# A five-hop graph kernel: gate relayout in pieces, two PSUM blocks per copy, two one-hots in one VectorE operation

## The diff under test

The five gate relayout DMAs leave ScalarE; SyncE issues the same relayout in 62 pieces, one per loop turn of hop 1, and waits for them at the end of that hop. The three `by_start` copies move from ScalarE to SyncE, the first ahead of the wait for the other two fields. ScalarE copies two pairs' banks together, one operation for each of the two weights. The two weighted key one-hots come from one `scalar_tensor_tensor` whose first operand is the counting row, put in PSUM bank 6 once, and whose weights are broadcast from SBUF.

```diff
+        psum = ctx.enter_context(nc.psum_tensor("bank", [P, 8, 512], f32))
+        bank = [psum[:, b, :] for b in range(8)]
...
+            def lay_gates(i, g, n):
+                sp.dma_start(gate_d[:, bass.ds(i * (g * K) + n * K, g * K)].rearrange("p (g k) -> p g k", k=K),
+                             gate_nat[bass.ds(i * (g * GE) + n * GE, g * GE)].rearrange("(g p k) -> p g k", p=P, k=K)
+                             ).then_inc(gate_laid, 16)
...
+            sp.dma_start(by_start[:, 2, :], overlapping(w_nat)).then_inc(starts_copied, 16)
+            sp.wait_ge(nat_stored, 32)
+            for field, of in enumerate((key_nat, row_nat)):
+                sp.dma_start(by_start[:, field, :], overlapping(of)).then_inc(starts_copied, 16)
...
                             with sp.Fori(0, n) as i:
+                                if h == 1:
+                                    lay_gates(i, g, g0)
...
-            def keep_pair(i, k, n, j):
-                if j == 0:
+            def keep_pairs(i, k, n, j):
+                if j == 1:
                     act.wait_ge(a_stored[n % 2], i * (32 * k) + 64 * (n // 2 + 1))
                 act.wait_ge(built, i * (QUADS * k) + (BUILT_BEFORE[1] + QUADS * n + j + 1 + PRE_BUILT))
-                nc.scalar.copy(a_half[:, n % 2, :, :, 2 * j:2 * j + 2].rearrange("p w c t -> p w t c"),
-                               build[j % 4][:, 0:4 * NC].rearrange("p (w t c) -> p w t c", w=KINDS, t=2)).then_inc(a_there, 1)
+                two = psum[:, 2 + (j - 1) % 4:4 + (j - 1) % 4, 0:4 * NC].rearrange("p b (w t c) -> p w c b t", w=KINDS, t=2)
+                for w in range(KINDS):
+                    last = nc.scalar.copy(a_half[:, n % 2, w, :, 2 * j - 2:2 * j + 2].rearrange("p c (b t) -> p c b t", t=2),
+                                          two[:, w])
+                last.then_inc(a_there, 2)
...
-            act.wait_ge(nat_stored, 32)
-            for field, of in enumerate((key_nat, row_nat, w_nat)):
-                act.dma_start(by_start[:, field, :], overlapping(of)).then_inc(starts_copied, 16)
...
-                                            keep_pair(i, k, k0 + b, j)
+                                            if j % 2 == 1:
+                                                keep_pairs(i, k, k0 + b, j)
...
-                    act.wait_ge(gate_stored, 64 * (GSTEPS + 1))
-                    for u in range(5):
-                        part = slice(u * G // 5 * GE, (u + 1) * G // 5 * GE)
-                        act.dma_start(gate_d[:, u * G // 5 * K:(u + 1) * G // 5 * K].rearrange("p (g k) -> p g k", k=K),
-                                      gate_nat[part].rearrange("(g p k) -> p g k", p=P, k=K)).then_inc(gate_laid, 16)
...
-                nc.vector.tensor_scalar(to[:, P:P + KEYS], iota_row[:, :], field(0), field(2), ALU.is_equal, ALU.mult)
-                nc.vector.tensor_scalar(to[:, P + KEYS:P + 2 * KEYS], iota_row[:, :], field(0), field(3), ALU.is_equal, ALU.mult
-                                        ).then_inc(hot_ready, 1)
+                counting = bank[6][:, 0:KEYS].rearrange("p (o n) -> p o n", o=1).to_broadcast([P, KINDS, KEYS])
+                weights = rec[:, b, 2:4, w:w + 1].to_broadcast([P, KINDS, KEYS])
+                nc.vector.scalar_tensor_tensor(to[:, P:P + 2 * KEYS].rearrange("p (w n) -> p w n", w=KINDS), counting, field(0),
+                                               weights, ALU.is_equal, ALU.mult).then_inc(hot_ready, 1)
...
+                if h == 1:
+                    link(nc.vector.tensor_copy(bank[6][:, 0:KEYS], iota_row[:, :]))
```

More of the change, by code:

```diff
@@ L188, in gnn_kernel @@
         merged = hot[:, 4 * P:4 * P + D + 1]
-        bank = [ctx.enter_context(nc.psum_tensor(f"bank{b}", [P, 512], f32)) for b in range(8)]
+        psum = ctx.enter_context(nc.psum_tensor("bank", [P, 8, 512], f32))
+        bank = [psum[:, b, :] for b in range(8)]
         acc = bank[0:2]
@@ L405, in general_hop @@
                         gate_part(i, 1, 0)
+                if h == 1:
+                    with sp.Fori(0, IT) as i:
+                        lay_gates(i, U, 0)
+                    sp.wait_ge(gate_laid, 16 * IT)
                 sp.wait_ge(q.zeroed, n + 1)
@@ L509, in _ @@
                                 sp.wait_ge(a_stored[b], 32 * 2 * BLOCKS + 64)
+                            sp.wait_ge(gate_laid, 16 * sum(n for n, g, k, g0, k0 in phases(1)))
                     sp.wait_ge(idx_ready, BEFORE[h] + U * h + GROUPS[h] + U)
@@ L532, in _ @@
                 elif h == 3:
-                    sp.wait_ge(gate_laid, 16 * 5)
                     sp.dma_start(weight[:, :], gate_d).then_inc(edge_in, 16)
```

## The program it belongs to

```python
edge_index = jnp.stack([src, dst])
h = jnp.maximum(_layernorm(x, axis=-1), 0.0)
x = x + segment_sum(h[src], dst)                                  # hop 0
h = jnp.maximum(_layernorm(x, axis=-1), 0.0)
x = x + segment_sum((proj[etype, src] + h_bias) * att, dst) + h @ loop_w   # hop 1; proj = h @ weight[r], 8 relations
h = jnp.maximum(_layernorm(x, axis=-1), 0.0)
x = x + elu(sgc(h, edge_weight, K=2) @ W.T + b)                   # hops 2 and 3, normalised by degree
h = jnp.maximum(_layernorm(x, axis=-1), 0.0)
x = x + ci * segment_sum(sigmoid(edge_attr @ ps_w.T) * (h * cj)[src], dst)  # hop 4, weighted by the gate
```

## The kernel as it stood

| what | value |
|---|---|
| median of 3 runs | 12620.73 us (12591.39 to 12625.08) |
| the profiled execution: time, span | 12544.2 us, 12542.4 us |
| busy share of the span: PE, DVE, ACT, POOL | 74%, 57%, 39%, 69% |
| hop 0's copy of a 128x392 bank (L687), mean | 488 ns |
| POOL, 8000 to 12540 us: busy, instructions | 3208.68 us, 3398 |
| DVE, busy in the same stretch | 1186.08 us |
| POOL, 1000 to 2200 us (hop 0): busy, instructions | 911.62 us, 947 |
| granted TensorE clock, 2700 to 3200 us | 0.56 |
| DMA share, 2400 to 2700 us; 3800 to 7000 us | 0.90; 0.57 |

### Its profile

How to read it: one execution, slowest core, us unless ns; L and a number is a source line. 1 busy time by engine, 2 the same in 40 slices (tenths; PEclk the granted TensorE clock), 3 DMA queues, 4 the chain that set the end, 5 groups by cost and what they waited for, 6 DMA issues and landing times.

```text
span 12542.4 us, 313216 instructions
## 1 busy us (share of the span) xinstructions
PE 9263.1 (74%) x91622; PEld 6560.9 (52%) x91622; DVE 7132.8 (57%) x31691; ACT 4949.8 (39%) x11416; POOL 8663.9 (69%) x8537
## 2 busy tenths in 40 slices
PE   0788888808888888888888875777767777577776
PEld 0566666603444444444444443666656666466666
DVE  4677777703998888888888886222222222422222
ACT  0444444400888888788888884000000000100000
POOL 1677777710677777777777775777767777377776
PEclk9999999955999999999999998888888888688888
DMA  6332222296655555555555556999989999499998
GB/s 171 99 87 83 86 86 85 86 61 89 221 212 202 212 207 207 204 210 208 205 207 206 211 203 235 302 310 308 307 276 309 306 303 311 135 310 308 305 306 267
DMA packets 1594602, 2647.99 MB, mean 211 GB/s; under 512 B 482034, under 2 KB 1308015, under 8 KB 1576751
## 3 DMA queue, kind: packets, MB, share of 16 engines
q1 hardware_dynamic: 1015891, 2280.18, 52.1%
q0 software_dynamic: 273696, 285.66, 9.0%
q10 hardware_dynamic: 303536, 64.49, 4.7%
HBM read 1714.77 MB, written 952.34 MB: 213 GB/s over the span
## 4 chain that ended last, share of the span: by engine, by line
POOL 45%; issue 18%; ACT 9%; PE 7%; DMA 7%; ACTq 6%; DVE 5%; SPq 1%; POOLq 1%; DVEq 0%
POOL rows L579 44%; ACT wide L679 7%; DMA rows<-table,idx_now 6%; ACTq L773 3%; PE bank L875 2%; ACT rows L662 2%; PE bank L817 1%; ACTq L669 1%; PE bank L854 1%; ACTq L672 1%; PE bank L844 1%; DVE hot L1182 1%; DVE hot L1183 1%; DVE hot L1181 1%; DMA wide<-agg 1%
## 5 line engine op out<-in xcount | busy, mean ns | idle before, releaser
L579 POOL DMA_INDIRECT rows<-table,idx_now x8425 | 8568.8, 1017 | 3372.6 <-issue 3185.3
L854 PE MATMUL bank<-wide,hs 128*64 128x128 f32 (+1 forms) x57624 | 3597.2, 279 | 325.9 <-DMA wide<-a_dram 216.1
L875 PE MATMUL bank<-hot 128*128 128x392 f32 x8192 | 3074.2, 514 | 879.0 <-ACT wide L679 723.5
L854 PEld LDWEIGHTS bank<-wide,hs 128*64 128x64 f32 x57624 | 3168.5, 150 | 711.1 <-issue 410.8
L679 ACT COPY wide<-bank 128x392 f32<-128x392 f32 x4096 | 2882.8, 871 | 9.5 <-PE bank L875 9.2
L1153 DVE COPY idx_now<-idx_all 128x5 int32 (+1 forms) x1685 | 330.4, 196 | 3997.3 <-DMA rows<-table,idx_now 3995.7
L875 PEld LDWEIGHTS bank<-hot 128*128 128x128 f32 x8192 | 1389.0, 191 | 2202.1 <-DVE hot L1183 1236.8
L844 PE MATMUL bank<-rows,pick 128*64 128x64 f32 (+1 forms) x16850 | 1396.9, 233 | 1136.2 <-DMA rows<-table,idx_now 1134.4
L844 PEld LDWEIGHTS bank<-rows,pick 128*64 128x64 f32 x16850 | 1192.3, 145 | 1662.4 <-issue 1325.7
L668 ACT COPY summed<-bank 64x64 f32<-64x64 f32 (+1 forms) x1685 | 375.5, 223 | 3635.4 <-PE bank L848 3428.4
L1183 DVE TENSOR_SCALAR hot<-iota_row,rec 128x196 f32<-128x196 f32 x4096 | 1579.6, 386 | 0.0
(11 more groups left out here) (147 smaller groups left out, 2445.6 us busy)
## 6 DMA issues: line engine op xcount, KB each, us to landing
wide<-a_dram SPq DMA_DIRECT2D x1344, 896.0 KB
a_dram<-wide SPq DMA_DIRECT2D x512, 896.0 KB
a_dram<-wide SPq DMA_DIRECT2D x512, 672.0 KB
rows<-table,idx_now POOLq DMA_INDIRECT x8425
attr<-in_edge_attr SPq DMA_DIRECT2D x103, 1024.0 KB
table<-wide SPq DMA_DIRECT2D x49, 512.0 KB, 3.2
agg<-summed ACTq DMA_DIRECT2D x1060, 16.0 KB
table<-hs SPq DMA_DIRECT2D x4, 3136.0 KB, 8.8
```

The source lines that it names most:

```text
L579: pool.indirect_dma_start(out=rows[:, slot, k, 0:D], out_offset=None, in_=table[h], in_offset=bass.IndirectOffsetOnAxis(ap=idx_now[:, slot ...
L854: return nc.tensor.matmul(d_acc[b][half, 0:cols], hs[:, c, :], block_c, start=(c < 2), stop=(c >= NC - 2))
L875: nc.tensor.matmul(build[j % 4][:, 0:2 * KEYS], hot_f[:, j % RING, 0:P], hot_f[:, j % RING, P:P + 2 * KEYS], start=True, stop=True).then_i ...
```

## A guess before measuring

The prediction took GpSimd's gathers and issue gaps to pace hop 1, with waits after hop 0 and in setup on the chain. It summed 285 + 55 + 300 = 640 us to 11,980 us, range 11,700 to 12,310.

## On the chip

Change in run time: +0.48%.

The changed kernel takes 12664.05 us (median of 7 runs, 12656.05 to 12680.48), the kernel before 12601.65 us (12585.35 to 12625.08): a ratio of 1.0048, 95% interval 1.0037 to 1.0058. It is slower by half a per cent, by more than the spread of the runs. The profiled execution has a span of 12662.2 us.

A forecast was written before the change was run, and what follows sets the result against it.

The forecast's parts named there:

- The relayout out of the way after hop 0: After hop 0: ScalarE's gate relayout, 316 us on the chain, goes; less some 30 us for SyncE's record copy, 285 us.
- The setup: Before hop 0: the first layernorm no longer waits for ScalarE's three field copies, issued by SyncE instead; about 55 us.
- In hop 1 GpSimd sets the pace: Hop 1: GpSimd almost never waits; one one-hot operation reading PSUM shortens gathers by 0.11 us each, counted as 300 us.
- ScalarE won't hold this back: Hop 1: ScalarE's 871 ns copies should come near hop 0's 488 ns, so ScalarE doesn't limit the gain.
- beside other work: Hop 1: the relayout pieces on SyncE run alongside other work, with no cost counted.
- The prediction's case for slower: Hop 1: pieces delay SyncE's block stores, new VectorE operation takes 0.85 us; hop 1 grows some 500 us; chance 0.08.

## Afterwards

### Why the prediction was wrong

The prediction was 640 us faster (11,980 us); the change made the kernel half a per cent slower. The main cause lies in hop 1. For each of its 625 groups of five gathers, TensorE also multiplies six or seven pairs of nodes into PSUM banks, one a pair; ScalarE copies the banks, scales the gathered rows, evacuates the group's sum and stores it (the window store). The change took work from GpSimd and from ScalarE. What then paced the hop is a closed round of waits between ScalarE and TensorE (evacuation, window store, scaling, first two copies, two pairs, group sum), which the change didn't shorten and in two ways lengthened. Hop 1, from the first pair's multiplication to the last one's, went from 4521.5 to 4968.5 us: 447 us more where 300 us less were counted, and more than the 328 us by which it starts earlier. Swapping two lines of ScalarE's order in the changed kernel, so that the scaling comes ahead of the evacuation, with the work of all engines as it was, took hop 1 to 4361.6 us and the kernel to 0.9612 of before; that shows the round.

**The relayout out of the way after hop 0: 285 us. Right.** With this part alone, hop 1 starts 288 us earlier. The projection behind it runs at a granted clock of 0.50 before and after (the 0.56 is the mean of a longer stretch), so nothing came from there, as assumed.

**The setup: 55 us. Right in kind, half the size.** The first layernorm's square moved from 171.3 to 144.0 us, by 27 us. The count took the whole time of the field copies, but beside them ran VectorE's own preparation, which before ended only at about 140.8 us: its next operation starts at 176.8 us, after 36.0 us of idle time for the square. No more than some 30 us were to be had.

**"In hop 1 GpSimd sets the pace", worth 300 us: the step that failed.** It was concluded from GpSimd almost never waiting. (The gap of 0.304 us a gather holds its 44 us of waits as well; the 596 us of issue gaps alone give 0.284 us, and 7.05 of the 7.14 us a group.) ScalarE's copies in the kernel before almost never waited either (4 us of 3000): the chain of waits there spends 27.4% on gathers and 15.7% on these copies, so two engines were close to their limit at once. What was foreseen for GpSimd's gathers came, and more of it: with the one-hots from one operation as the only change they fell from 1126 to 953 ns, where 0.11 us were expected. But a group went from 7.14 only to 6.96 us, the kernel gained 93 us where 300 were counted, and the chain went over to ScalarE's copies (47.6%). With the copies of two banks at once beside it nothing was left of that: hop 1 takes 4668.8 us with those copies alone, and 4679.1 us with both and the earlier setup, where GpSimd waits 552 of 3000 us.

**"ScalarE won't hold this back", its copies coming near 488 ns. The size was right (483 ns), the conclusion wrong.** With both engines relieved it is the order of ScalarE's work that holds a group, not the amount. For TensorE the first result of the copies counts: as two pairs' banks are now copied together, two banks come free after two operations (0.87 us), where before one came free after one of 871 ns. Nothing is gained there, and an odd pair is left over behind some groups. TensorE then builds three pairs ahead instead of four and idles 2.3 us; its granted clock behind that was 0.64 where the trace was looked at. These two-bank copies alone cost 147 us in hop 1 and put the kernel at 1.0132 of before. With the pairs shared out in even numbers, the same copies gave 0.9969.

**The pieces run "beside other work" in hop 1, put at nothing: the second step that failed.** They hold up hop 1 by 176 us in the kernel before and by 289 us in the changed one, so moving the relayout there gave back most of what it gained: with the pieces as the only change the kernel took 12415.79 us against 12543.10, a gain of 127 us. The prediction's case for slower had this, but by another way: it looked at the block stores in SyncE's queue. ScalarE's copies, which would have to wait for those, wait for TensorE alone in the changed kernel (482.3 of 482.3 us). The trace shows ScalarE waiting for the window stores to land, 173 us of 3000, and 6.6 us with the relayout put back on ScalarE. The other half of that case was wrong: the new VectorE operation takes 0.615 us, not 0.85, and the two that it replaces took 0.378 and 0.386 us, not about 0.29.

The sum, from the profiled executions: hop 1 starts 328 us earlier; it takes 147 us more by the two-bank copies, 289 us more by the pieces, and the 10 us that are left over for the one-hot operation and the setup are too few to say anything; the rest is 1 us. (The parts are taken in this order; the pieces alone cost 176 us.) That is 119 us of the 120 us between the profiled executions. What these runs leave open is which packets a window store waits behind: its longest waits come with the pieces, but waits of up to 2.7 us are also seen without them. Open too is what the swap of ScalarE's two lines would do in the kernel before.

### What to carry to other kernels

An engine that never waits in the profile needn't set the pace alone: two can be without idle time at once, and a gain on one then ends where the other stands. The next thing to read is the chain of waits over one period, to see which operations lie in the closed round. Only what lies in that round is worth shortening at that point, and moving an operation out of it (here five scalings, by two lines) can be worth more than halving the work of an engine. When buffers are handed back in pairs, look at what an odd one does, and count a short idle time of TensorE with the slower clock that may follow it.

### What the runs showed of the hardware

- ScalarE copies 128x392 float32 elements from PSUM in 871 ns when each write is a single element 128 bytes from the last, and in 483 ns when four neighbours are written together. The number of elements and of operations is the same; the order in which PSUM is read changed with it, and the two weren't tried apart.
- A gather's issue on GpSimd takes 1126 ns beside the two float32 one-hots read from SBUF (1084 to 1144 in the other kernels with them), and 949 to 962 ns beside the one operation that reads the counting row from PSUM. The Trainium skill ("VectorE: DVE Perf Modes", section "Why PSUM operands drop a tier") says that VectorE's two-port mode needs both read ports of SBUF, and that PSUM has only one for it. Its section "Two Vector instructions with no wait between them" calls the second of these shared with GpSimd. The shorter gathers agree with both, but no run here shows the port itself.
- One operation of 392 elements from PSUM (615 ns) took VectorE 1502 us for 2444 pairs, so 0.615 us a pair; the two of 196 from SBUF took 2054 us for 2688, so 0.764 us a pair, beside slower gathers.
- In the changed kernel a small window store issued four us after a relayout piece was waited for until 9.2 us behind its issue (5040.4 to 5049.6 us). The Trainium skill ("DMA: Bandwidth & Descriptors", section "Queues, rings and completion order") says that the queues of SyncE and ScalarE have their rings on the same 16 DMA engines, which take turns between them. That agrees with the delay across queues here; which packets made it wasn't tried.
